# A macaron block on one core: another order of the attention steps, and other places for statistics, routing and placement

### Which function is being tuned?

```python
x = x + 0.5 * ffn(layernorm(x))       # 8 experts of 128 -> 256 -> 128, the best 2 for each row
x = x + attn(layernorm(x))
x = x + 0.5 * ffn(layernorm(x))

def attn(X):                          # 16 heads of 64, causal, at most 128 keys back
    Q, K, V = X @ Wq + bq, X @ Wk, X @ Wv
    R = X @ Wr + br                   # 10 numbers for each row and head
    extra = einsum('bhtn,ntp->bhtp', R, D)   # D[n, t, p] = b_nd[n, t - p]
    logits = Q K^T / 8 + mask + extra
    return (softmax(logits) @ V) @ Wproj + bproj
```

### What was edited?

In each step the scores now come first, the product with the values is taken apart from the transposes (two steps behind for the transposes, three for the product), and the band's copy follows the exponentials. The values get a fourth bank. The row statistics `stats(x..)` go from an attention step to the end of the next group's projection stage; `route_a` is split in two; steps of the output projection, routing and placement have other numbers.

```diff
-LAG = 2
+PT_LAG, LAG = 2, 3
 def z_steps(g):
-    return (6, 12, 15) if g < NGROUP - 1 else (6, 11, 15)
+    return 7, 11, 15
-def stats_step(g):
-    return 3 if g < NGROUP - 1 else 8
+def norm_step(g):
+    return 3 if g < NGROUP - 1 else 9
 def turn_step(g):
-    return stats_step(g) + (5 if g < NGROUP - 1 else 4)
+    return norm_step(g) + 2
 def logits_step(g):
-    return turn_step(g) + (2 if g < NGROUP - 1 else 1)
+    return turn_step(g) + 1
 def place_step(g):
-    return 14 if g < NGROUP - 1 else 16
+    return 10 if g < NGROUP - 1 else 15
-def late(g, s):
-    return s < 2 or (s >= 1 and bool(step_uses(g, s - 1)))
-        v_bank = [bank[6], bank[7], acc]
+        v_bank = [bank[6], bank[7], acc, bank[3]]
 # GpSimd
-                    if p == 2 * stats_step(g) + 2 and g >= 1:
+                    if p == 4 and g >= 1:
                         rstd_of(f"x{3 + g}")
 # ScalarE, attention(g), step s
+                    if s == 0:
+                        nc.scalar.activation(warm[:, :], epst[:, 0:1], ACT.Exp)
+                        v_out(g, 0)
                     if s < NQ:
-                        if s == 0:
-                            nc.scalar.activation(warm[:, :], epst[:, 0:1], ACT.Exp)
-                            e_out(g, 4)
-                            v_out(g, 0)
-                        if s > LAG:
-                            av_out(g, s - LAG - 1)
-                        if s + 4 < NQ and not late(g, s):
-                            e_out(g, s + 4)
...
                         for i in range(4):
...
-                            if (s == 1 and i == 1) or (s >= 2 and s + 4 < NQ and late(g, s) and i == 0):
-                                e_out(g, s + 4)
+                    if s == NQ and g + 1 < NGROUP:
+                        qk_out(g + 1, 0)
+                    if s == NQ + 2 and g + 1 < NGROUP:
+                        qk_out(g + 1, 5)
+                    if s >= LAG:
+                        av_out(g, s - LAG)
+                    if s < 3:
+                        v_out(g, (3, 4, 7)[s])
+                    if s + 4 < NQ:
+                        e_out(g, s + 4)
                     if s == logits_step(g) + 1 and g >= 1:
                         route_exp(1 + g)
-                    if s >= NQ:
-                        av_out(g, s - LAG - 1)
...
+                    if s - norm_step(g) in (0, 1) and g >= 1:
+                        half = s - norm_step(g)
+                        normalise(f"x{3 + g}", range(2 * half, 2 * half + 2))
+                    if s in (NQ, NQ + 1) and g + 1 < NGROUP:
+                        qk_out(g + 1, 1 if s == NQ else 4)
 # VectorE, end of qkv(g)
+                if g:
+                    dve.wait_ge(z_added, g)
+                    stats(f"x{3 + g}")
 # VectorE, attention(g), step s
-                    for k in range(2):
-                        if s >= LAG:
-                            pt_out(g, 2 * (s - LAG) + k)
-                        if 1 <= s <= NQ:
-                            recip(g, 2 * (s - 1) + k)
-                    if s == X_STEP + 1 and g + 1 < NGROUP:
-                        x_lo(g + 1)
+                    if 1 <= s <= NQ:
+                        recip(g, 2 * s - 2)
+                        recip(g, 2 * s - 1)
...
-                        if s == stats_step(g) and g >= 1:
-                            dve.wait_ge(z_added, g)
-                            stats(f"x{3 + g}")
+                    if PT_LAG <= s < NQ + PT_LAG:
+                        pt_out(g, 2 * (s - PT_LAG))
+                        pt_out(g, 2 * (s - PT_LAG) + 1)
+                    if s == X_STEP + 1 and g + 1 < NGROUP:
+                        x_lo(g + 1)
+                    if s == logits_step(g) + 1 and g >= 1:
+                        route_max(1 + g)
 # TensorE, qkv(g)
-                    for i in (0, 1, 2, 4):
+                    for i in (0, 1, 2, 4, 5):
                         qk(g, i)
-                qk(g, 5)
 # TensorE, attention(g), step s
-                    p0, u = 2 * (s - LAG), s - LAG
-                    if s >= LAG:
...
-                        pt(g, p0)
...
-                        pt(g, p0 + 1)
-                    if s + 4 < NQ and not late(g, s):
-                        e_mm(g, s + 4)
-                    if u >= 1:
-                        av(g, u - 1, 1)
                     if s < NQ:
                         scores(g, s)
                     elif g + 1 < NGROUP:
-                        qk(g + 1, 2 * (s - NQ))
-                    if s + 4 < NQ and late(g, s):
+                        qk(g + 1, (0, 2, 5)[s - NQ])
...
+                    if s >= LAG:
+                        av(g, s - LAG, 0)
+                    if s < 2:
+                        for j in range(3 * s + 1, 3 * s + 4):
+                            values(g, j)
...
+                    if PT_LAG <= s < NQ + PT_LAG:
+                        pt(g, 2 * (s - PT_LAG))
+                        pt(g, 2 * (s - PT_LAG) + 1)
+                    if s + 4 < NQ:
                         e_mm(g, s + 4)
-                    if u >= 0:
-                        av(g, u, 0)
...
+                    if s == PT_LAG:
+                        values(g, 7)
+                    if s >= LAG:
+                        av(g, s - LAG, 1)
...
-                av(g, NQ - 1, 1)
```

More of the change, by code:

```diff
@@ L845, in v_out @@
                 c = 512 * (j % 2)
-                nc.scalar.activation(vt[:, 1 + j // 2, c:c + 512], v_bank[j % 3][:, :], ACT.Copy).then_inc(v_done[0], 1)
+                nc.scalar.activation(vt[:, 1 + j // 2, c:c + 512], v_bank[j % 4][:, :], ACT.Copy).then_inc(v_done[0], 1)
             def qkv(g):
@@ L880, in attention @@
                         x_route(3 + g)
+                    if s == 0:
+                        nc.scalar.activation(warm[:, :], epst[:, 0:1], ACT.Exp)
+                        v_out(g, 0)
                     if s < NQ:
-                        if s == 0:
-                            nc.scalar.activation(warm[:, :], epst[:, 0:1], ACT.Exp)
-                            e_out(g, 4)
-                            v_out(g, 0)
-                        if s > LAG:
-                            av_out(g, s - LAG - 1)
-                        if s + 4 < NQ and not late(g, s):
-                            e_out(g, s + 4)
[L890 to L895, removed]
                         for i in range(4):
-                            if (s, i) in ((0, 2), (1, 1), (1, 3)):
-                                v_out(g, 3 if s == 0 else 4 if i == 1 else 7)
                             n = 4 * s + i
@@ L905, in attention @@
                                                  accum_out=sums[:, n:n + 1]).then_inc(p_ready, 1)
-                            if (s == 1 and i == 1) or (s >= 2 and s + 4 < NQ and late(g, s) and i == 0):
-                                e_out(g, s + 4)
+                    if s == NQ and g + 1 < NGROUP:
[8 more added lines that the diff above has]
+                        e_out(g, s + 4)
                     if s == logits_step(g) + 1 and g >= 1:
                         route_exp(1 + g)
-                    if s >= NQ:
-                        av_out(g, s - LAG - 1)
[L912 to L919, removed]
+                    if s - T_STEP in (2, 3) and g + 1 < NGROUP:
+                        half = s - T_STEP - 2
+                        normalise(f"t{g + 1}", range(2 * half, 2 * half + 2))
+                    if s - norm_step(g) in (0, 1) and g >= 1:
[3 more added lines that the diff above has]
+                        qk_out(g + 1, 1 if s == NQ else 4)
             normalise("x0")
@@ L1011, in route_a @@
                 f, b, nb = ROUNDS[j]
-                lg_, dl_, _, _, _, _, _, mx_ = route_bufs(j)[0:8]
+                lg_ = route_bufs(j)[0]
                 if f == 0:
@@ L1020, in route_a, with route_max @@
                     v.tensor_copy(lg_, misc[:, 0:nb * E].rearrange("p (t e) -> p t e", t=nb)).then_inc(misc_done, 1)
-                    dve.wait_ge(misc_done, use + 1)
+            def route_max(j):
+                f, _, nb = ROUNDS[j]
+                lg_, dl_, _, _, _, _, _, mx_ = route_bufs(j)[0:8]
+                if f == 1:
+                    dve.wait_ge(misc_done, USE["r", j + 2] + 1)
                     v.memset(gate[:, 3:4], 0.0).then_inc(rt_link, 1)
@@ L1266, in v_out @@
                 c = 512 * (j % 2)
-                v.tensor_copy(vt[:, 1 + j // 2, c:c + 512], v_bank[j % 3][:, :]).then_inc(v_done[1], 1)
+                v.tensor_copy(vt[:, 1 + j // 2, c:c + 512], v_bank[j % 4][:, :]).then_inc(v_done[1], 1)
             def pt_out(g, p):
@@ L1305, in attention @@
                                                    accum_out=nmx[:, n:n + 1]).then_inc(l_ready, 1)
[L1306 to L1314, removed]
-                        if s == stats_step(g) and g >= 1:
-                            dve.wait_ge(z_added, g)
-                            stats(f"x{3 + g}")
+                    if s < 2:
+                        v_out(g, (1, 5)[s])
```

(66 more changed lines are left out.)

### What does the profiler show before the change?

One profiled execution on the slowest core, in us unless ns is written; L12 is line 12 of the kernel. 1 busy time (PEld: TensorE's weight loads), 2 busy tenths in 40 slices (PEclk: granted clock), 3 DMA queues, 4 the chain that ended last, 5 costly groups with the idle time before them and its releaser, 6 DMA issues.

```text
span 584.6 us, 16151 instructions
## 1 busy us (share of the span) xinstructions
PE 494.5 (85%) x5286; PEld 388.4 (66%) x5286; DVE 414.8 (71%) x1613; ACT 356.3 (61%) x1068; POOL 274.2 (47%) x350
## 2 busy tenths in 40 slices
PE   4767569998899999999799998899998779999960
PEld 3435458786667777667677676777767658788850
DVE  5878347875687754788945779774876867987962
ACT  5445247665587756688645888545877448566640
POOL 7464606511066650477530776410778533126725
PEclk9969779999999999999999999899999989999995
DMA  8653255323677703786305777106777102234532
GB/s 275 231 188 96 76 157 176 85 67 109 155 201 198 198 13 79 188 211 182 96 10 145 189 187 199 37 6 176 199 202 202 52 28 88 72 106 127 136 109 72
DMA packets 113778, 77.79 MB, mean 133 GB/s; under 512 B 9745, under 2 KB 110209, under 8 KB 113697
## 3 DMA queue, kind: packets, MB, share of 16 engines
q1 hardware_dynamic: 109600, 68.37, 41.8%
q0 software_dynamic: 4096, 8.40, 4.9%
HBM read 42.62 MB, written 34.11 MB: 131 GB/s over the span
## 4 chain that ended last, share of the span: by engine, by line
PE 44%; DVE 19%; issue 14%; POOL 9%; ACT 8%; DMA 4%; SPq 1%; POOLq 0%; DVEq 0%; ACTq 0%
PE bank L1724 6%; POOL xs L578 5%; PE av_banks L1715 4%; ACT work L903 4%; PE bank L1687 3%; DVE work L1301 3%; PE bank L1434 3%; DVE work L1273 3%; PE bank L1436 3%; PE bank L1435 3%; PE bank L1537 2%; PE bank L1552 2%; PE bank L1540 2%; PE bank L1538 2%; PE av_banks L1573 2%
## 5 line engine op out<-in xcount | busy, mean ns | idle before, releaser
L643 POOL TENSOR_TENSOR work<-work,rsum 128x384 f32<-128x384 f32 x128 | 103.6, 826 | 152.3 <-DVE rsum L1277 151.4
L903 ACT ACTIVATE work<-work,nmx 128x192 f32<-128x192 f32 x256 | 113.5, 445 | 27.9 <-DVE nmx L1301 23.7
L1273 DVE COPY work<-bank 128x384 f32<-128x384 f32 x128 | 69.2, 548 | 31.3 <-PE bank L1687 30.8
L1301 DVE CUSTOM_DVE_ANT_0 work<-bank,wide 128x192 f32<-128x192 f32 x256 | 76.0, 353 | 16.4 <-issue 15.2
L603 POOL DMA_INDIRECT wide<-ys,idx x64 | 61.7, 964 | 55.2 <-PE bank L1540 22.2
L1715 PEld LDWEIGHTS av_banks<-work,vt 64*64 64x64 f32 x2048 | 56.4, 133 | 45.7 <-DVE work L1273 22.9
L1715 PE MATMUL av_banks<-work,vt 64*64 64x128 f32 (+1 forms) x2048 | 72.4, 256 | 14.1 <-DVE work L1273 10.2
L1687 PE MATMUL bank<-ident,work 128*128 128x128 f32 x384 | 59.7, 284 | 6.7 <-POOL work L643 4.9
L1143 DVE TENSOR_TENSOR work<-bank,work 128x256 f32<-128x256 f32 x99 | 41.4, 418 | 24.6 <-ACT work L785 22.9
L785 ACT ACTIVATE work<-bank 128x256 f32<-128x256 f32 x99 | 38.1, 384 | 33.1 <-PE bank L1540 29.1
L1678 PE MATMUL bank<-kt,qt 64*64 64x192 f32 x1024 | 54.6, 329 | 0.9 <-DVE qt L1220 0.9
(11 more groups left out here) (244 smaller groups left out, 1192.8 us busy)
## 6 DMA issues: line engine op xcount, KB each, us to landing
wide<-skew SPq DMA_DIRECT2D x64, 384.0 KB, 4.6
skew<-es SPq DMA_DIRECT2D x128, 128.0 KB
es<-xs SPq DMA_DIRECT2D x47, 128.0 KB, 2.4
ys<-work SPq DMA_DIRECT2D x47, 128.0 KB
xs<-work SPq DMA_DIRECT2D x1, 1984.0 KB, 7.4
xs<-work SPq DMA_DIRECT2D x2, 960.0 KB, 6.1
skew<-kt SPq DMA_DIRECT2D x4, 384.0 KB, 2.7
x<-in_L_attn_X SPq DMA_DIRECT2D x4, 256.0 KB, 3.9
```

What stands on the lines that cost most here:

```text
L643: nc.gpsimd.tensor_tensor(pn_s[p % 4].rearrange("p (h c) -> p h c", h=2), ex_s[p % 4].rearrange("p (h c) -> p h c", h=2), ri, ALU.mult).th ...
L903: nc.scalar.activation(ex_s[n // 2 % 4][:, WIN * (i % 2):WIN * (i % 2) + WIN], lg_s[n % 8], ACT.Exp, bias=nmx[:, n:n + 1], scale=-1.0, acc ...
L1273: v.tensor_copy(pt_s[p % 4], ptb[p % 2][:, 0:2 * WIN]).then_inc(pt_done, 1)
L1301: v.tensor_tensor_reduce(out=lg_s[n % 8], in0=bank[(2 * s + i % 2) % SCORE_BANKS][:, 256 * (i // 2):256 * (i // 2) + WIN], in1=wide[:, s % ...
```

### How long did it take before?

| | |
|---|---|
| time, median of 3 runs | 587.85 us (584.73 to 590.4) |
| the profiled execution: its own time, and its span | 586.28 us, 584.6 us |
| TensorE matmul / weight load busy | 494.5 us (85%) / 388.4 us (66%) |
| VectorE, ScalarE, GpSimd busy | 414.8 (71%), 356.3 (61%), 274.2 us (47%) |
| chain that ended last | TensorE 44%, VectorE 19%, issue 14%, GpSimd 9%, ScalarE 8%, DMA 4% |
| granted TensorE clock, mean | 0.96 |
| one exponential of 128x192 (x256) | 445 ns |
| one copy of transposes, 128x384 (x128) | 548 ns |

### Did it help?

The edit cost 4.5% of the run time.

The changed kernel takes 615.8 us (median of 10 runs, 609.3 to 622.5) against 587.7 us before: a ratio of 1.0453, 95% interval 1.0411 to 1.0495. The profiled execution has a span of 610.7 us and took 612.5 us.

The account below looks back on a forecast made before the run. The prediction took TensorE to carry the attention stages, with 22.6 us idle there as the most to win and no other engine full. About 40 per cent, 9 us, would come back: 588 - 9 = 579 us, range 565 to 594.

Parts of the forecast that it names:

- TensorE's idle time, 22.6 us in the attention stages: Four attention stages: TensorE carries the work, so a new order can win at most its idle time, 255 - 232.4 = 22.6 us.
- 40 per cent of the idle comes back: Attention stages: not all of TensorE's idle time is won back, only about 40 per cent, 9 us.
- The old waits: Attention steps: with the product one step after its transposes, TensorE should no longer wait for VectorE's copy; no separate size.
- a loop of 3.2 us a step: Band's copy, store, load and use, with the later copy: 6.2 + 3.4 = 9.6 us per three steps, close to present pace.
- The rival for a slower kernel, 596 us: Attention steps: later band copy makes VectorE wait in most steps; with drain and last placement 8 us; slower by over 1%: 0.21.
- The last placement ahead of the last copy of transposes: Last placement ahead of the last copy: counted only within the slower rival's 8 us in all, no size of its own.
- The third step of draining: Group ends: a third step of draining is added per group, but filled with the next group's projections; no separate size.
- The statistics moved to the projection stage: Row statistics leave the attention steps for the projection stage, where VectorE has room; about 1 us a group.

### Why was the prediction wrong?

The forecast was 579 us, 9 us faster, with a range of 565 to 594 us; the kernel became 26.4 us slower, 614.1 us (615.8 over all ten runs), outside the range.

The main cause is one move: ScalarE copies the next bias band out of the shared bank `misc` after the step's four exponentials and after its copy of the product with the values, not before or early among the exponentials. The output projection, the turns (transposes of normalised rows), the routing and the placement's prefix (its running counts) use the same bank and stand behind that copy on TensorE, and the next step's scores stand behind them. TensorE's idle time for that copy ahead of those users went from 2.6 to 20.7 us. With the copy alone put back to the middle of the exponentials the changed kernel took 602.7 us: 11.4 of the 26.4 us, the largest part that any one move gave back.

Point by point:

- *TensorE's idle time, 22.6 us in the attention stages, is the most that can be won.* The most that it could win, but the step from "it carries the work" to "40 per cent of the idle comes back" failed. The old waits did go (the products with the values had waited 10.2 us for VectorE's copies of the transposes, of which one wait of 4.1 us is left, and the transposes 4.9 us for GpSimd, of which nothing is left). New ones came at other places of the same fixed order: 20.7 us for the band's copy and 15.3 us, from 3.2, for the product's copy, which ScalarE also does after the exponentials.
- *The later band copy costs only through the band's way to VectorE, a loop of 3.2 us a step that stays close to the pace.* This is the step that failed. That way was not what bound: with all band loads but the first four left out the kernel still took 607.8 us, and TensorE still waited 19.9 us for the copy. The copy also frees the bank, and the forecast didn't look at who claims that bank next. The rival for a slower kernel, 596 us, named the late copy too, but by VectorE waiting for the band in most steps; those waits came to 4.3 us in all.
- *The clock was taken as it stood.* It didn't stay: in the steps of the second and third groups the granted clock fell from 1.00 and 0.97 to 0.97 and 0.93. With the copy put back both were 1.00, and TensorE was busy 6.7 us less from first to last scores with the same matmuls, two thirds of the 9.7 us that came back in those stretches. The Trainium skill, "TensorE: Matmul & The Clock Gate", section "A second HAM failure mode: psum-queue depth-cycling", tells of a kernel whose short idles between groups of matmuls make the clock swing between its two levels, paid for between the bursts. The trace here agrees on the swing (1.00, 0.98, 0.59 and 1.00 in four stretches of 4 us, with waits of 1.75 and 1.32 us ahead of the fall); the price stands in the matmuls themselves, 1.44 us for scores that otherwise took 0.88.
- *The last placement ahead of the last copy of transposes* was named only as part of the rival that costs 8 us in all. TensorE stood 4.1 us idle for it. With the placement behind that copy the kernel took 610.4 us, 3.7 less by the medians with overlapping intervals, and the stretch after the last scores fell by 4.0 us in the trace. With the band's copy put back too it took 598.3 us, 15.8 us less: the two add.
- *The third step of draining is filled with the next group's projections.* Not quite: the three gaps between groups grew from 81.8 to 86.1 us and were still 86.0 with the copy and the last placement put back. That the third step of lag makes this is argued from the order of work (one more step's product, and behind it in the trace one more pair of transposes, lie after the last scores), not shown by a run of its own. The same work left the steps (3285 matmuls recorded from first to last scores before, 3153 after), so they should have become shorter, and they didn't.
- *The statistics moved to the projection stage win about 1 us a group.* No such gain can be read: the step that they left in groups 2 and 3 became 0.5 us shorter, but so did the same step of group 1, which never held them. Where they went they cost next to nothing: before the third group VectorE is done with them 0.2 us after the group's first scores end.

What remains with both put back is 10.7 us over the kernel before. In the traces 4.8 us of it lie in the steps, where ScalarE's copy of the product is now TensorE's longest wait (27.2 us in all), and 4.2 in the gaps. No run tells the new order of the steps and the third step of lag apart, so the cause of this rest stays open. The bank's several users could not be told apart by giving the projection a bank of its own, as all eight banks are in use; that was not tried.

### What carries over to other kernels?

When a copy out of a shared buffer is moved, list who takes that buffer next and what stands behind them in the fixed order of their engine, not only who reads the copy: here the readers had slack and the next owner had none. The Trainium skill, "Perfetto Trace Analysis", section "Matmuls", asks for independent groups of matmuls to rotate through different banks so that emptying one overlaps the next; with one bank for five users the traces show that the price hangs on the order, 2.6 us of waits before and 20.7 after. And the deeper pipeline here removed the waits on one buffer only to meet the next engine that works in a fixed order: count the waits by releaser before and after, not the one that was to go.

### What did the runs show of the hardware?

TensorE's clock fell although its longest wait in the 12 us ahead of the fall was 1.75 us. In the windows view of the changed kernel (columns as before: TensorE, weight loads, VectorE, ScalarE, GpSimd, granted clock):

```profile
256.00:260.00 4.00, 2.25 (x54) 1.87 (x47) 1.51 (x8) 2.51 (x9) 3.67 (x5) 1.00 0.76 208
260.00:264.00 4.00, 2.68 (x39) 2.25 (x41) 2.63 (x13) 2.61 (x10) 1.66 (x3) 0.98 0.67 186
264.00:268.00 4.00, 4.00 (x55) 3.29 (x47) 2.38 (x13) 1.86 (x8) 1.15 (x2) 0.59 0.63 160
268.00:272.00 4.00, 3.01 (x52) 2.83 (x48) 2.07 (x10) 0.99 (x3) 1.61 (x2) 1.00 0.27 66
```

TensorE had waited 1.75 us for the copy at 256.3 and 1.32 us at 261.4. From 264 to 268 the granted clock was 0.59 in the mean, most of it at the lower of the two levels, 1.2 GHz, and the scores of that step took 1.44 us for 0.88. With the copy put back to the middle of the exponentials the waits at the same two places were 0.34 and 0.25 us, and the granted clock was 1.00 from 252 to 276 us. Over the steps of groups 2 and 3 it was 1.00 in the three kernels with the copy put back (but 0.97 in the third group of the one with that group's placement late, as in the kernel before), and 0.90 to 0.97 in the three that kept the new order and the late copy. So waits of one to two microseconds were, as far as these runs show, paid a second time in the matmuls behind them; how much waiting it takes no run here tells. That TensorE is then busy for 4.00 of 4 us looks like good use in the busy shares; only the clock column shows that it isn't.
